# Larger weight loads in an adaLN transformer block: two slots of 512 KB in place of four of 256 KB, and one expert load in place of two

**Profile.** The page is one execution under the profiler, slowest core; times in us unless marked ns, Lnnn a source line. Parts: engine busy times, 40 slices in busy tenths (PEclk is TensorE's granted clock), DMA queues, the critical chain, the costliest instruction groups (busy, mean ns, idle before and its releaser), DMA issues.

```text
span 4237.9 us, 47680 instructions; the slowest of 8 cores (4213.6 to 4237.9 us)
## 1 busy us (share of the span) xinstructions
PE 2830.2 (67%) x17938; PEld 1440.1 (34%) x17938; DVE 1115.8 (26%) x2186; ACT 1043.7 (25%) x1366; POOL 420.6 (10%) x596
## 2 busy tenths in 40 slices
PE   3333345586767676767677676179999999995630
PEld 0111114253434444444444333134444444442310
DVE  1333331202121202020202132622233222231146
ACT  1111112433324251607070700311111111110022
POOL 2111110000000000000000000011222212221000
PEclk9555557797979897979888878579999999997755
DMA  8777751101010101010100046247787777764101
GB/s 134 134 138 139 139 110 16 15 6 15 6 16 6 16 3 18 3 18 1 21 1 11 1 100 139 21 40 65 62 73 67 64 65 63 62 62 53 25 30 50
DMA packets 390436, 212.93 MB, mean 50 GB/s; under 512 B 329794, under 2 KB 354370, under 8 KB 383042
## 3 DMA queue, kind: packets, MB, share of 16 engines
q0 software_dynamic: 359440, 151.06, 33.1%
q1 hardware_dynamic: 29618, 50.43, 3.8%
q10 hardware_dynamic: 1152, 8.39, 0.5%
HBM read 352.48 MB, written 8.39 MB: 85 GB/s over the span
## 4 chain that ended last, share of the span: by engine, by line
PE 52%; ACT 17%; DVE 15%; DMA 8%; issue 6%; POOL 1%; DVEq 1%; ACTq 0%; POOLq 0%
PE p L222 39%; PE ps L222 13%; ACT pt L655 13%; DMA wm_bf<-wmod 6%; DVE bno L341 1%; DMA pslab<-proj_w 1%; DVE h L395 1%; DVE kg L501 1%; DVE sc L574 1%; DVE u_ring L358 1%; ACT h L450 1%; ACT row L273 1%; DVEq L1099 1%; DVE pt L564 1%; DVE h L848 1%
## 5 line engine op out<-in xcount | busy, mean ns | idle before, releaser
L222 PE MATMUL p<-h,webf 128*128 128x512 bf16 x4096 | 903.2, 384 | 4.9 <-DVE wbc L283 4.9
L655 ACT ACTIVATE pt<-ps,bias_g,consts 128x1024 bf16<-128x1024 f32 x512 | 616.0, 1203 | 140.2 <-PE ps L222 100.9
L222 PEld LDWEIGHTS p<-h,webf 128*128 128x128 bf16 x4096 | 404.5, 99 | 502.0 <-issue 30.8
L222 PE MATMUL p<-vtm,pt 128*128 128x129 bf16 x4096 | 346.2, 232 | 192.1 <-ACT pt L655 191.6
L222 PEld LDWEIGHTS p<-vtm,pt 128*128 128x128 bf16 x4096 | 268.6, 103 | 433.2 <-issue 432.3
L952 ACT ACTIVATE silu_r<-p,befm 128x512 bf16<-128x512 f32 x256 | 175.9, 687 | 741.9 <-PE p L222 729.7
L222 PE MATMUL ps<-qg,kg 128*128 128x512 bf16 x1024 | 336.9, 420 | 3.6 <-ACT bias_g L604 3.6
L198 POOL DMA_DIRECT2D webf<-expert_w x256 | 223.8, 880 | 989.7 <-PE p L222 809.6
L222 PE MATMUL p<-h,qkvbf 128*128 128x512 bf16 x1024 | 263.3, 402 | 87.1 <-ACT h L450 37.3
L222 PE MATMUL ps<-wm_bf,sfm 128*1 128x512 bf16 x384 | 186.5, 603 | 169.1 <-DMA wm_bf<-wmod 168.7
L965 DVE TENSOR_TENSOR tmp_bf<-silu_r,wbc 128x512 bf16<-128x512 bf16 x224 | 155.1, 692 | 543.2 <-ACT silu_r L952 531.5
(11 more groups left out here) (142 smaller groups left out, 2296.3 us busy)
## 6 DMA issues: line engine op xcount, KB each, us to landing
webf<-expert_w POOLq DMA_DIRECT2D x256, 256.0 KB, 6.4
xst<-xb SPq DMA_DIRECT2D x48, 1024.0 KB, 5.6
wm_bf<-wmod POOLq DMA_DIRECT2D x192, 256.0 KB, 6.0
qkvbf<-wq_t POOLq DMA_DIRECT2D x32, 256.0 KB, 4.1
wo_bf<-wo_t POOLq DMA_DIRECT2D x32, 256.0 KB, 16.1
pslab<-proj_w POOLq DMA_DIRECT2D x32, 256.0 KB, 10.2
yout<-xout ACTq DMA_DIRECT2D x8, 1024.0 KB, 3.9
qkvbf<-wk_t POOLq DMA_DIRECT2D x16, 256.0 KB, 5.0
```

Source lines behind the costliest of these rows:

```text
L222: e.matmul(o, l, r, start=st, stop=sp), inc=inc, waits=waits)
L655: em = s_op(lambda e, sb=sb, g=g: e.activation(pt[:, sb, :], PS[:, sb * 2:(sb + 1) * 2, :], AF.Exp, bias=bias_g[:, g % 2:g % 2 + 1], scale ...
```

**Starting point.**

| | us |
|---|---|
| time, median of 2 runs | 4230.09 (4229.56 to 4230.63) |
| the profiled execution, its own time | 4239.52 |
| its span, slowest core | 4237.9 |
| PE busy in the span | 2830.2 |
| ACT busy | 1043.7 |
| DVE busy | 1115.8 |
| PE matmuls of the modulation row, busy / idle before them | 186.5 / 169.1 |
| PE matmuls of the experts, busy / idle before them | 903.2 / 4.9 |

**Task.**

```python
mod = (_silu(L0_c) @ L0_wmod).reshape(L0_c.shape[0], 6, 1, -1)   # wmod: 2048 x 12288
sa, ca, ga, sb, cb, gb = (mod[:, 0], mod[:, 1], mod[:, 2], mod[:, 3], mod[:, 4], mod[:, 5])
...
h = _layernorm(x, axis=-1) * (1 + ca) + sa
x = x + ga * _L0_attn_ref(h, L0_attn_wq, L0_attn_wk, L0_attn_wv, L0_attn_wo)
h = _layernorm(x, axis=-1) * (1 + cb) + sb
x = x + gb * _L0_ffn_ref(h, ...)
# in _L0_ffn_ref: all 8 experts, each with the weight that the top-2 router gives it
h = jnp.einsum('td,edf->etf', xf, expert_w) + expert_b[:, None, :]
expert_out = jax.nn.silu(h)
combined = jnp.einsum('etf,te->tf', expert_out, full_w.reshape(-1, E)).reshape(B, S, D)
```

**Modification.** The modulation weights go through two slots of 128 x 2048 in place of four of 128 x 1024. There are 6 blocks of 2048 columns in place of 12 of 1024; each load feeds four matmuls, and the four PSUM rows of a block are reused by the next one, where two pairs alternated. One block comes before the first tile, the others after tiles 2, 7, 12, 17 and 22. In the expert stage a slab comes by one load of 512 KB, and a PSUM bank is reused as soon as ACT has read it.

```diff
-    wm_bf = _place(nc, r3, "wm_bf", [128, 4, 1024], BF16, 0)
+    wm_bf = _place(nc, r3, "wm_bf", [128, 2, 2048], BF16, 0)
...
-    NJB = (6 * D) // 1024
-    wm_slot_mm = {i: None for i in range(4)}
+    NJJ = (6 * D) // 2048
+    wm_slot_mm = {0: None, 1: None}
...
+    def emit_mod_jb(jj):
+        lms = [0, 0, 0, 0]
         for dc in range(DC):
-            sl = (jb * DC + dc) % 4
+            sl = (jj * DC + dc) % 2
             w = []
             if wm_slot_mm[sl] is not None:
                 w.append(("sT", wm_slot_mm[sl]))
             ld = gload(f"sLw{sl}", wm_bf[:, sl, :],
-                       bass.AP(wmod, dc * 128 * (6 * D) + jb * 1024,
-                               [[6 * D, 128], [1, 1024]]), waits=w)
+                       bass.AP(wmod, dc * 128 * (6 * D) + jj * 2048,
+                               [[6 * D, 128], [1, 2048]]), waits=w)
             w2 = [ld, ("sS", sil)]
-            if dc == 0 and jb >= 2:
-                w2 += [("sS", mod_evac[2 * (jb - 2)]),
-                       ("sS", mod_evac[2 * (jb - 2) + 1])]
...
+            if dc == 0 and jj >= 1:
+                w2 += [("sS", mod_evac[4 * (jj - 1) + q]) for q in range(4)]
+            for q in range(4):
+                lms[q] = mm(PS[0:1, q, :], sfm[:, dc:dc + 1],
+                            wm_bf[:, sl, q * 512:(q + 1) * 512],
+                            start=(dc == 0), stop=(dc == DC - 1),
+                            inc=True, waits=w2 if q == 0 else ())
+            wm_slot_mm[sl] = lms[3]
+        for q in range(4):
+            mod_evac[4 * jj + q] = s_op(
+                lambda e, q=q, jj=jj: e.copy(
+                    mod_row[0:1, jj * 2048 + q * 512:jj * 2048 + (q + 1) * 512],
+                    PS[0:1, q, :]),
+                inc=True, waits=[("sT", lms[q])])
...
     emit_mod_jb(0)
-    emit_mod_jb(1)
...
-        if tc % 3 == 2 and next_jb < NJB:
+        if tc % 5 == 2 and next_jb < NJJ:
...
-            for hf in range(2):
...
-                wld = gload(f"sLw{ws}", webf[:, ws, hf * 8:(hf + 1) * 8, :],
-                            bass.AP(expert_w,
-                                    e_i * D * D + (hf * 8 * 128) * D + ic * 128,
-                                    [[D, 128], [128 * D, 8], [1, 128]]),
-                            waits=cw)
...
+            wld = gload(f"sLw{ws}", webf[:, ws, :, :],
+                        bass.AP(expert_w, e_i * D * D + ic * 128,
+                                [[D, 128], [128 * D, 16], [1, 128]]),
+                        waits=cw)
...
-                    w.append(("sV", comb_v.get(pk, 0)))
+                    w.append(("sS", silu_last.get(pk, 0)))
...
+                silu_last[(e_i, ic)] = sm
```

More of the change, by code:

```diff
@@ L291, in build_program @@
                inc=True, waits=[ld_c])
-    NJB = (6 * D) // 1024
-    wm_slot_mm = {i: None for i in range(4)}
+    NJJ = (6 * D) // 2048
+    wm_slot_mm = {0: None, 1: None}
     mod_evac = {}
-    def emit_mod_jb(jb):
-        bs = (jb % 2) * 2
-        lm0 = lm1 = 0
+    def emit_mod_jb(jj):
+        lms = [0, 0, 0, 0]
         for dc in range(DC):
-            sl = (jb * DC + dc) % 4
+            sl = (jj * DC + dc) % 2
             w = []
@@ L398, in build_program @@
     emit_mod_jb(0)
-    emit_mod_jb(1)
     x_ready[0] = load("sLx0", xst[:, 0, :], bass.AP(xb, 0, [[D, 128], [1, D]]))
     x_ready[1] = load("sLx1", xst[:, 1, :], bass.AP(xb, 128 * D, [[D, 128], [1, D]]))
-    next_jb = 2
+    next_jb = 1
     for tc in range(NTC):
         emit_h1_tc(tc)
-        if tc % 3 == 2 and next_jb < NJB:
+        if tc % 5 == 2 and next_jb < NJJ:
             emit_mod_jb(next_jb)
             next_jb += 1
-    while next_jb < NJB:
+    while next_jb < NJJ:
         emit_mod_jb(next_jb)
@@ L903, in build_program @@
     silu_marks = {}
+    silu_last = {}
     comb_v = {}
@@ L917, in build_program @@
             ws = (e_i * DC + ic) % 4
-            wld = 0
-            for hf in range(2):
[L920 to L925, removed]
-                wld = gload(f"sLw{ws}", webf[:, ws, hf * 8:(hf + 1) * 8, :],
-                            bass.AP(expert_w,
-                                    e_i * D * D + (hf * 8 * 128) * D + ic * 128,
-                                    [[D, 128], [128 * D, 8], [1, 128]]),
-                            waits=cw)
+            cw = []
+            if we_slot_t[ws] is not None:
+                cw.append(("sT", we_slot_t[ws]))
+            else:
+                cw.append(("sT", oproj_t))
+            wld = gload(f"sLw{ws}", webf[:, ws, :, :],
+                        bass.AP(expert_w, e_i * D * D + ic * 128,
+                                [[D, 128], [128 * D, 16], [1, 128]]),
+                        waits=cw)
             lm = 0
@@ L950, in build_program @@
                 prevc = 0
+            silu_last[(e_i, ic)] = 0
             for tcb in range(2):
```

**Predicted.** The prediction took TensorE to bound the expert stage and round trips of weight loads the modulation stage. Its terms, 55 + 8 + 23 - 5 = 81 us, with a little hidden, gave 4305 us, 1.8% slower, range 4250 to 4345.

**Effect.** Run time went up by 2.0%.

The changed kernel is slower: its undisturbed runs took 4314.78 to 4318.37 us (median 4316.58), those of the kernel before 4229.56 to 4235.82 (median 4232.56). The ratio is 1.0199, 95% interval 1.0186 to 1.0211, which is 84 us, on the line of 2 per cent. In some executions of every kernel here the cores of a die were granted a lower clock; those runs are left out, and a profile taken in one is read on a core of the other die.

The account below looks back on a forecast made before the run.

Parts of the forecast that it names:

- the two likelier outcomes: Whole kernel: a time within 2% of before, chance 0.56, or slower by over 2%, chance 0.40.
- attention needs the finished modulation row: End of the modulation stage: nearly all of the 81 us lies on the path, since attention needs the finished modulation.
- The sum: Whole kernel: 55 + 8 + 23 - 5 = 81 us of loss, nearly all on the path.
- The blocks: Modulation stage: five double blocks of 66 us, each against two of 27.5, cost 5 x 11 = 55 us.
- a round: Modulation block: one refilling of the slots, 7.9 us before and about 8.9 us after, seven in a double block.
- bound by round trips: Modulation stage before: rounds of refilling slots set a block's time, 7.9 us each, of which 5.83 us is landing.
- an unchanged landing: Modulation loads: a doubled load lands in the present median, 6.0 us, since two carry what four carried.
- The runs of tiles: Token tiles between blocks: five runs fewer lose 5 x 4.6 = 23 us.
- a head start: First tile after a block: statistics ran ahead during the block, so a run of three took 26.3 us, not 30.9.
- The start: Double block before the first tile: slots freed later lose 8 x 0.96 = 8 us.
- the experts: Expert stage: single larger load and earlier PSUM release give back at most PE's 4.9 us of waiting.
- 6 us as hidden: Whole kernel: a little of the 81 us loss is hidden, giving 4305 us.

**Why the prediction was right.**

**Time and cause.** The forecast was 4305 us, between 4250 and 4345; the kernel took 4316.58 us against 4232.56 before, a ratio of 1.0199 (1.0186 to 1.0211). That lies on the line of 2 per cent, so it cannot tell the two likelier outcomes apart (within 2 per cent, given 0.56, and slower than that, given 0.40). The main cause is the first stage, the modulation blocks and the layer-norm tiles in turn, which ended at 716.7 us in place of 626.2 on the same core. After it next to nothing changed: the expert stage took 1033.4 us against 1031.9, and the expert part of the change by itself gave 0.9989 (0.9958 to 1.0019). The cause has two halves, tried one by one. With the blocks merely put in pairs after every fifth tile, at the old load size, the kernel was 0.81% slower (0.41 to 1.2). With only two slots of 512 KB, at the old places, it was 0.64% slower (0.36 to 0.93). Together they cost 84 us, more than 34 + 27 = 61, though the intervals of the two (17 to 51 us, 15 to 39) leave that difference little above the noise. The traces show 18.7 us of it in the runs of tiles: with the load size alone, half blocks that end without copies made these 11.2 us shorter, and in the changed kernel two more copies before each of six runs made them 7.5 us longer than with the pairing alone.

The forecast held that attention needs the finished modulation row. The row itself was finished only 18 us later than before (628 against 610 us). What attention waited for is the end of the stage: PE reads the row after the last tile, and nine tiles now follow the last block, where two did. The sum holds all the same, because PE takes blocks and tiles one after the other, and it adds up both.

**The blocks: 55 us forecast, 55.8 measured on core 0, 53.3 in the mean of all cores.** The forecast said that a slot is released after four matmuls instead of two, that a doubled load lands in the 6.0 us of a single one, and that only five blocks find 1 MB loaded ahead instead of ten. In the trace a round is 8.73 us ((324.4 / 5 - 3.8) / 7), forecast 8.9, and a landing 6.3 us in the median. The ten small blocks had 30 rounds of 7.67 us, the five large ones have 35.

**The limit, by the trace another than the forecast said.** It held the old stage to be bound by round trips. By the trace the old blocks kept the 16 DMA engines full, 99.6% of the time at 138 GB/s in the first ones, so a landing of 6 us was mostly waiting behind the three other loads in flight. This is read off the busy share; more slots of 256 KB, which would test it, were not tried. The new blocks are the ones bound by round trips: with two slots, one stands empty while PE works through its four matmuls (1.88 us) and the next load is issued (0.49 us), and the engines are busy 77.4% of the time at 124 GB/s. The forecast's reason for an unchanged landing, the same bytes in flight, gave nearly the right number, 6.3 us for 6.0. Four slots of the same 512 KB, with all else as changed, ended the stage at 597.4 us in the mean of the cores, against 713.8 with two slots and 625.7 before, and took 0.9928 (0.9896 to 0.9959) of the time of before. So the loss that came with the larger loads was one of having only two of them in flight.

The Trainium skill, DMA: Bandwidth & Descriptors, Anatomy of one DMA, puts a load at a fixed cost of about 2 us that does not grow with size and a part that does. No run here shows the two parts: 256 KB landed in 6.0 us with four loads in flight, 512 KB in 6.3 us with two and in some 10 us with four, so the landings went by what else was in flight. The Trainium skill, in the section Bandwidth of the same page, advises loads of 1 MiB and more for 75% of the peak rate and above; the loads here write 256 and 512 KB. From 256 to 512 KB the rate fell, 138 to 124 GB/s, while the slots held the same bytes in sum, and it rose to 166 only when the slots were doubled as well.

**The runs of tiles: 23 us forecast, 30.4 measured; this term was sized too low.** Each block taken away loses a head start, because statistics of the next tile run during a block. The forecast's 4.6 us for each of five is borne out by the pairing alone, where the runs grew by 22.9 us. What it left out is ACT: the changed block ends in four copies of the row where two stood, each 0.66 us from one to the next, and the next tile's square root waits behind them in ACT's order. Two more copies before each of six runs are 7.9 us by that spacing; the changed kernel's runs measured 7.5 us longer than those of the pairing alone.

**The start: 8 us forecast, 4.3 measured, and the experts: 5 us of gain forecast, none measured.** The first was too high; with the load size alone changed the start grew by 6.6 us. The second was given as an upper bound and should have stayed out of the sum: PE's 4.9 us of waiting in that stage ended on the broadcast of the router's weights (`wbc`), as the page's row said, which the change does not touch.

**The sum.** In the mean of the eight cores 53.3 + 4.3 + 30.4 = 88 us in the stage, against 55 + 8 + 23 = 86 forecast, and the spans of the profiled executions grew by 88 us too; the medians of the runs differ by 84. So the closeness of the sum is in part luck: the tiles were put 7 us too low, the start 4 us too high and the blocks 2. The forecast then took off 5 us for the experts and 6 us as hidden, and neither showed.

**What to carry to other kernels.**

Before a load is doubled in a ring of slots with a fixed number of bytes, look at how full the DMA engines are while the ring runs. Here they were full, so the larger load could win only by cheaper bytes, and with two slots in place of four it first lost the overlap that kept them full. If memory allows, keep the count of slots and double the load, as the run with four slots of 512 KB did. Where an engine works through blocks and tiles in program order, count how often it changes between them: each change here let one megabyte of weights arrive for nothing and gave the tiles a start of some 4.6 us.

**What the runs showed of the hardware that was not expected.**

The larger rows were cheaper for each byte. Loads that write 2 KB to each partition moved 138 GB/s with the engines 99.6% busy. For loads that write 4 KB the rate divided by the busy share is 166 / 1.036 = 160 GB/s with four slots and 124 / 0.774 = 160 GB/s with two. That is 16% more on core 0; over all cores, from 20 to 60 us, the same quotient was 129 to 140 GB/s before, 149 to 159 after and 162 to 165 with four slots of 512 KB. The changed kernel had cheaper bytes too, but with its engines idle a quarter of the time it could not use them.

With four loads of 512 KB in flight each landed in some 10 us, against 6.3 with two: with the engines full, as here, a landing is mostly a queue, and no measure of what one load costs.
